# Attention scores contracted over 100 and 102 array rows in place of 126 and 128

## The chip, the cores and the metric

The kernel runs on one NeuronCore of a Trainium2 chip. The metric is the device time of one execution in microseconds (us). The engines are TensorE (PE, with its weight loads shown apart as PEld), VectorE (DVE), ScalarE (ACT), GpSimd (POOL) and SyncE (SP), which here only issues DMAs.

## The reference

The input is x of shape (16, 512, 256). One layer is computed: block-sparse attention, then a mixture of experts with a dense branch and a gate.

```
x = x + layernorm(attention(layernorm(x)))
    q, k, v = x Wq' + bq, x Wk' + bk, x Wv' + bv          # 16 heads of 16 features
    8 blocks of 64 tokens; each query block meets only some key blocks:
    blocks 0 and 7 meet all; 1 meets 0,1,2,7; 6 meets 0,5,6,7; the others 0, own +-1, 7
    context = softmax(q k' / 4) v over the blocks that are met
x = x + layernorm(ffn(layernorm(x)))
    xn = layernorm(z) * gamma + beta;  abel = gelu(xn A + a)
    top 2 of 8 experts by xn G + g:  moe = sum share_e * (gelu(xn W1_e + b1_e) W2_e + b2_e)
    moe = moe expm(g0) expm(g1) expm(g2);  gate = sigmoid([abel, moe] c + c0)
    ffn(z) = z + abel (1 - gate) + moe gate
```

## The kernel before

The program has three parts that run one after the other: `front` (projections, attention, the first layer norms, routing, matrix exponentials), `experts` (the routed expert products) and `last` (gate, mix, last layer norm). The change lies in `front`.

`front` is a software pipeline over the 16 batches of 512 tokens. Step s projects and takes row maxima for batch s, runs scores, exponentials and the product with v for batch s-1, normalizes the context of batch s-2 and routes batch s-3. All engines walk through the same steps; each engine's order is written out by hand (a few first and last steps unrolled, the middle ones in a loop of two), and semaphores tie them together. Within a step PE, DVE and ACT go through twelve "quads" of four units each.

The scores are computed with more than the plain product of q and k in one matmul. For each head there is a stack of rows for q (`qst`) and one for k (`kst`), both bfloat16, one stack row to one SBUF partition and so to one row of the TensorE array:

- rows 0 to 95: six groups of 16 features. q and k are each split into three bfloat16 parts (SyncE writes the parts to `split_spill` in HBM and reads them back as `w<-split_spill`, L532 and L540); the six groups are the products of parts that matter.
- rows 96 to 99: four mask rows (1 in q against -1e30 in k), so that a block pair that must not meet is driven down.
- two rows with the maximum of each query as two bfloat16 parts in q (`mrow`), against -1 in k, so that the second score matmul gives score minus maximum. They are rows `MAX_ROW` and `MAX_ROW + 1`.

Before the change `MAX_ROW` is 126. The rows 100 to 125 are zero in both stacks. The maxima's matmuls (`max_unit`, L723) contract over rows 0 to 125, since the maximum is not known yet; five matmuls for each of 16 heads, 80 a batch, into the four PSUM banks `work`, which DVE reduces with `reduce_max` (L1126). At the end of a step PE transposes the maxima (`turn_max`, L733), ACT and DVE make `mrow` from them, and SyncE writes it into the two rows of `qst` with 8 DMAs of one row each (L604). In the next step `score_unit` (L743) contracts over all 128 rows, 96 matmuls a batch into the two banks `scT`, which ACT turns into `pexp` by an exponential (L956); `pv_quad` (L760) multiplies with v. The wait for the written maxima stands ahead of the first score unit of a batch.

The mask rows, the zero rows and the -1 rows come from two host arrays, `qrows` and `krows`, loaded once (L514, L515) and cast by DVE into the four stacks (two buffers of q and k) at the start (L1082). They stay there for the whole of `front`; only rows 0 to 95 and the two maxima rows are written again for each batch.

The stacks of q and k lie in memory that later holds the expert weights.

Of the kernel before, what the change touches and what calls it, by code (L numbers as in the profile page):

```python
# [24 lines left out]
P = 128  # L25
EPS = 1e-5
HEADS, DH, BLK = 16, 16, 64
# [23 lines left out]
NGRP = len(Q_PART)  # L51
MASK_ROW = NGRP * DH
N_MASK = 4
N_MAX = 2
MAX_ROW = P - N_MAX
K_SCORE = MAX_ROW
K_EXP = MAX_ROW + N_MAX
BIG = 1e30
# [16 lines left out]
def constants():  # L75


    import numpy as np

    q = np.zeros((K_EXP - MASK_ROW, 8 * BLK), np.float32)  # L80
    k = np.zeros((K_EXP - MASK_ROW, 8 * BLK), np.float32)
    for r, (left, right) in enumerate(HOLES):
        for pos, blk in enumerate(ORDER):
            cols = slice(pos * BLK, (pos + 1) * BLK)
            if blk in left:
                q[r, cols] = 1.0
            if blk in right:
                k[r, cols] = -BIG
    k[MAX_ROW - MASK_ROW:] = -1.0
    return q, k, np.eye(P, dtype=np.float32)  # L90


# [50 lines left out]
def wait(eng, s, value):  # L143

    if not isinstance(value, int) or value > 0:
        eng.wait_ge(s, value)
# [65 lines left out]
def front(nc, outer, a, z, kept, w1, w2, b1, b2):  # L212
# [7 lines left out]
    with ctx:  # L220
        def sb(name, shape, dt=F32):
            return ctx.enter_context(nc.sbuf_tensor(name, shape, dt))
# [32 lines left out]
        mx = sb("mx", [P, NT * HEADS])  # L255
        mrow = sb("mrow", [NT * HEADS, N_MAX, P], BF16)
        pexp = sb("pexp", [P, NPB, S])
# [220 lines left out]
        def full(eng, s, w, what):  # L478

            eng.wait_ge(w_full[w], upto(s, w, what) + 1)  # L480
# [27 lines left out]
        def _(sp):  # L508
# [51 lines left out]
            def step(s, par, i):  # L560
# [38 lines left out]
                if here(s, 0):  # L599
                    freed(sp, s, 0, "turn")  # L600
                    for t in range(NT):
                        for part in range(N_MAX):
                            r = MAX_ROW + part
                            sp.dma_start(qst[par][r:r + 1, :, t * P:(t + 1) * P],  # L604
# [38 lines left out]
        def _(pe):  # L643
# [91 lines left out]
            def score_unit(b, par, q, n):  # L735
# [3 lines left out]
                if q == 0 and n == 0:  # L739
                    pe.wait_ge(s_mrow, (b + 1) * NT * N_MAX * 16)  # L740
                wait(pe, s_exp, u - 1)
# [168 lines left out]
        def _(act):  # L910
# [19 lines left out]
            def first_max(b):  # L930
                full(act, b, 0, "turn")
                wait(act, s_mrow, b * NT * N_MAX * 16)
                nc.scalar.copy(mrow[:, 0, :], work[0][0:NT * HEADS, 0:P]).then_inc(s_m1, 1)
# [1043 lines left out]
```

## Time and profile before

| | us |
|---|---|
| median of 3 runs (lowest, highest) | 2000.01 (1998.09, 2002.51) |
| profiled execution, its own time | 2002.51 |
| its span from first to last instruction | 2000.7 |
| PE busy | 1591.1 (80%) |
| DVE busy | 1223.5 (61%) |
| ACT busy | 928.4 (46%) |
| POOL busy | 707.2 (35%) |

The profile counts a matmul as busy from its start to a modelled end, so that short matmuls that follow each other with gaps still show a high share. The granted clock of TensorE is given as a share of full speed: it has two levels, 1.00 (2.4 GHz) and 0.50 (1.2 GHz), and a value between them is a stretch with some time at each. A stretch with a granted clock of c spent a share 2 x (1 - c) of its time at 1.2 GHz. The pipeline's steps run from about 105 us (end of step 0) to 1219 us, the expert products from about 1362 to 1898 us, and `last` after that.

### The profile page before, as it was taken

The page shows a single profiled execution, that of the slowest core. Times are in us where ns is not written, and L with a number is a line of the kernel's source. Part 1 is how long each engine was busy: PE and PEld are TensorE (multiplying, and loading weights), DVE is VectorE, ACT ScalarE, POOL GpSimd, SP SyncE. Part 2 cuts the span into 40 slices and gives each one's busy share as a digit, 9 for nine tenths or more (in the row PEclk, how much of TensorE's full clock was granted, in tenths as well). Part 3 has the DMA queues.
Part 4 walks back from the last instruction along what each step waited for, and adds up shares of the span by engine and source line. Part 5 has one row for each costly group of instructions (what it writes and reads, how often), then busy time and mean ns, then how long its engine had stood idle before and what let it go on. Part 6 is the DMA issues. An engine that isn't in the chain of part 4 may idle for free. (4 is left out here: it accounts for less than half of the span.)

```text
span 2000.7 us, 35686 instructions
## 1 busy us (share of the span) xinstructions
PE 1591.1 (80%) x10365; PEld 1075.6 (54%) x10430; DVE 1223.5 (61%) x3633; ACT 928.4 (46%) x1788; POOL 707.2 (35%) x716
## 2 busy tenths in 40 slices
PE   3878888887887887887888887747999999999800
PEld 2534444444444444444444444536888888888700
DVE  6746765765765765765756755333565656565367
ACT  1045655655655655655656657412333333333234
POOL 1011223413413413314324313432445444444457
PEclk9889999999999998999999999978999999999955
DMA  3453256256265355364365351564665665566477
GB/s 118 78 107 83 55 124 134 82 126 144 72 127 118 89 137 112 81 146 105 90 148 101 82 138 66 167 204 104 139 137 97 142 135 113 123 135 119 49 257 253
DMA packets 185576, 241.78 MB, mean 121 GB/s; under 512 B 24584, under 2 KB 156048, under 8 KB 185296
## 3 DMA queue, kind: packets, MB, share of 16 engines
q1 hardware_dynamic: 158544, 203.58, 40.2%
q0 software_dynamic: 26880, 36.33, 10.9%
q8 instruction: 76, 1.25, 0.3%
q14 instruction: 76, 0.62, 0.1%
HBM read 133.40 MB, written 105.91 MB: 120 GB/s over the span
## 5 line engine op out<-in xcount | busy, mean ns | idle before, releaser
L956 ACT ACTIVATE pexp<-scT 128x512 f32<-128x512 f32 x768 | 440.6, 599 | 366.0 <-PE scT L743 323.7
L1126 DVE TENSOR_REDUCE mx<-work 128x1 f32<-128x320 f32 (+2 forms) x1024 | 493.3, 549 | 60.1 <-PE work L723 57.8
L1600 POOL DMA_INDIRECT y_rows<-rows_add,row_of x144 | 227.0, 1576 | 294.6 <-DMA y_rows<-rows_add,row_of 210.0
L723 PE MATMUL work<-w 126*128 126x320 bf16 (+4 forms) x1280 | 268.0, 302 | 60.3 <-DVE mx L1126 26.6
L743 PE MATMUL scT<-w 128*128 128x192 bf16 (+3 forms) x1472 | 258.8, 274 | 62.8 <-ACT pexp L956 56.9
L1632 PE MATMUL h_ps<-inT,w1c 128*128 128x256 f32 x1152 | 262.1, 381 | 2.4 <-DVE inT L1684 2.4
L1645 PE MATMUL o_ps<-w,hT 128*128 x1152 | 260.4, 379 | 0.0
L1632 PEld LDWEIGHTS h_ps<-inT,w1c 128*128 128x128 f32 x1152 | 219.7, 191 | 33.1 <-issue 3.1
L743 PEld LDWEIGHTS scT<-w 128*128 128x128 bf16 x1536 | 125.6, 98 | 205.4 <-ACT pexp L956 141.6
L1575 ACT ACTIVATE rows_add<-rows_out,row_share 128x257 f32<-128x257 f32 x144 | 65.6, 503 | 355.2 <-DVE rows_out L1700 256.5
L1645 PEld LDWEIGHTS o_ps<-w,hT 128*128 128x128 f32 x1152 | 213.4, 190 | 26.1
L1399 POOL DMA_INDIRECT z_rows<-z,to_row x128 | 125.6, 981 | 239.3 <-DVE to_row L1221 118.4
L723 PEld LDWEIGHTS work<-w 126*128 126x128 bf16 x1280 | 110.4, 98 | 162.1 <-DVE mx L1126 78.0
L1378 POOL TENSOR_TENSOR split<-resid,split 128x512 bf16<-128x512 f32 x64 | 73.5, 1158 | 248.9 <-ACT split L928 248.9
L1693 DVE TENSOR_TENSOR rows_out<-o_ps,b 128x512 f32<-128x512 f32 x72 | 49.9, 693 | 158.6 <-PE o_ps L1645 158.6
L700 PE MATMUL work<-xnT,wqkv 128*128 128x512 f32 x256 | 131.2, 662 | 10.1 <-issue 9.4
L1386 POOL TENSOR_TENSOR x<-x,ctxn 128x256 f32<-128x256 f32 x64 | 46.5, 728 | 245.2 <-ACT ctxn L947 245.2
L1567 ACT ACTIVATE hT<-h_ps,b1c 128x256 f32<-128x256 f32 x288 | 112.3, 463 | 38.0 <-PE h_ps L1632 38.0
L1110 DVE SCALAR_TENSOR_TENSOR resid<-work,bqk_sb,split 128x512 f32<-128x512 f32 x64 | 47.7, 750 | 109.2 <-ACT split L923 89.8
L1137 DVE RECIPROCAL rden<-turn 128x16 f32<-128x16 f32 x64 | 15.8, 247 | 151.4 <-PE turn L775 151.4
L760 PE MATMUL pv<-pexp,vaug 128*32 128x192 f32 (+3 forms) x1536 | 105.4, 393 | 1.2 <-ACT pexp L956 0.9
L760 PE MATMUL pv<-pexp,b 128*32 128x192 f32 (+3 forms) x1536 | 104.7, 392 | 0.0
(173 smaller groups left out, 2172.2 us busy)
## 6 DMA issues: line engine op xcount, KB each, us to landing
w<-split_spill SPq DMA_DIRECT2D x384, 128.0 KB, 5.9
split_spill<-split SPq DMA_DIRECT2D x64, 384.0 KB, 4.7
rows_in<-z_rows SPq DMA_DIRECT2D x72, 265.0 KB, 4.7
y_rows<-pre SPq DMA_DIRECT2D x16, 514.0 KB, 6.6
y<-y_rows SPq DMA_DIRECT2D x16, 514.0 KB, 6.1
x_rows<-x SPq DMA_DIRECT2D x16, 512.0 KB, 2.7
abel_rows<-pre SPq DMA_DIRECT2D x16, 512.0 KB, 5.5
abel_in<-abel_rows SPq DMA_DIRECT2D x16, 512.0 KB, 4.5
```

What stands on the lines that cost most here:

```text
L700: ins = nc.tensor.matmul(work[w][:, :], wqkv[:, k, col:col + P], xnT[:, k, :], start=(k == 0), stop=(k == KC - 1))
L723: ins = nc.tensor.matmul(work[t][:, at:at + hi - lo], tile(qst[par][0:K_SCORE, h, :], t), kst[par][0:K_SCORE, h, lo:hi], start=True, stop= ...
L743: ins = nc.tensor.matmul(scT[n % 2][:, at:at + hi - lo], tile(kst[par][0:K_EXP, h, :], t), qst[par][0:K_EXP, h, lo:hi], start=True, stop=True)
L760: ins = nc.tensor.matmul(pv[32 * n:32 * n + 32, lo:hi], vaug[par][:, t, h, :], pexp[:, (q * GROUP + n) % NPB, at:at + hi - lo], start=(c = ...
L956: nc.scalar.activation(pexp[:, (q * GROUP + n) % NPB, :], scT[n % 2][:, :], ACT.Exp, scale=DH ** -0.5).then_inc(s_exp, 1)
L1126: nc.vector.reduce_max(mx[:, c:c + 1], work[t][:, 0:n], AX_X).then_inc(w_free[t], 1)
L1378: nc.gpsimd.tensor_tensor(split[:, m, 2, :], resid[:, m % 2, :], split[:, m, 1, :], ALU.subtract).then_inc(s_split, 1)
L1399: pool.indirect_dma_start(kept.z_rows, bass.IndirectOffsetOnAxis(ap=idx, axis=0), zb[bp][:, j, :], None).then_inc(g_scat[bp], 16)
L1567: nc.scalar.activation(hT[par][:, f, :], h_ps[par][:, f * RT:(f + 1) * RT], ACT.Gelu, bias=b1c[par][:, f:f + 1]).then_inc(e_hT, 1)
L1600: pool.indirect_dma_start(kept.y_rows, bass.IndirectOffsetOnAxis(ap=row_of[n][:, r:r + 1], axis=0), rows_add[n % 2][:, r, :], None, comput ...
L1632: ins = nc.tensor.matmul(h_ps[par][:, f * RT:(f + 1) * RT], w1c[par][:, k, f * P:(f + 1) * P], inT[par][:, k, :], start=(k == 0), stop=(k ...
L1645: ins = nc.tensor.matmul(o_ps[par][:, r * D:(r + 1) * D], hT[par][:, f, r * P:(r + 1) * P], w2[:, bass.ds(e, 1), f, :].rearrange("p o d -> ...
```

## The change

`MAX_ROW` becomes `MASK_ROW + N_MASK`, which is 100. The rows of the maxima follow directly on the mask rows, and the 26 zero rows are gone. `K_SCORE` (the contraction of the maxima's matmuls) goes from 126 to 100 and `K_EXP` (that of the score matmuls) from 128 to 102. The host arrays `qrows` and `krows` shrink from 32 rows to 6, and with them the two loads and the four casts at the start.

```
-MAX_ROW = P - N_MAX                                   # 126
+MAX_ROW = MASK_ROW + N_MASK                           # 100
 K_SCORE = MAX_ROW
 K_EXP = MAX_ROW + N_MAX

-    q = np.zeros((K_EXP - MASK_ROW, 8 * BLK), np.float32)
-    k = np.zeros((K_EXP - MASK_ROW, 8 * BLK), np.float32)
+    q = np.zeros((N_MASK + N_MAX, 8 * BLK), np.float32)
+    k = np.zeros((N_MASK + N_MAX, 8 * BLK), np.float32)
...
-    k[MAX_ROW - MASK_ROW:] = -1.0
+    k[N_MASK:] = -1.0
```

No instruction is added, removed or moved on any engine: the five engines' lists are the same before and after. Only the number of partitions changes in the matmuls of L723 and L743 and their weight loads, in the casts of L1082 and the loads of L514 and L515, and the destination partitions (126 and 127 before, 100 and 101 now) in the DMAs of L604.

## Rows read from the trace of the kernel before

**Rows 1.** The span and the mean granted clock.

```profile
core 0: 2000.7 us, clock 0.941
```

**Rows 2.** Stages: stretch, its length, busy us and count by engine, granted clock, DMA.

```profile
0.00:105.10 105.10, 65.96 (x261) 41.38 (x262) 70.95 (x123) 14.10 (x24) 7.34 (x12) 0.92 0.40 93
105.10:1218.70 1113.60, 908.21 (x6920) 508.12 (x6981) 732.02 (x2036) 647.48 (x1150) 337.52 (x358) 0.97 0.48 109
...
1362.00:1898.00 536.00, 530.49 (x2588) 466.39 (x2588) 304.61 (x1020) 171.23 (x432) 244.00 (x212) 1.00 0.57 117
```

**Rows 3.** The page's slices of 50 us each: granted clock in tenths of full speed.

```profile
PEclk9889999999999998999999999978999999999955
```

**Rows 4.** What PE waited for, 105 to 1219 us: total, times, longest.

```profile
PE scT L743 <- ACT pexp L956: 54.4, 80, 2.0
...
PE work L723 <- DVE mx L1126: 24.4, 34, 1.1
```

**Rows 5.** Groups by shape, whole span: matmuls and weight loads of L723 and L743.

```profile
L743 PE MATMUL scT<-w 128*128 128x192 bf16 x768 | 155.6, 250 | 13.3 <-ACT pexp L956 13.1
L723 PE MATMUL work<-w 126*128 126x512 bf16 x256 | 100.0, 391 | 8.4 <-DVE mx L1126 4.1 <-DVE gE L1102 1.9 <-ACT gET L987 0.6
...
L743 PE MATMUL scT<-w 128*128 128x512 bf16 x192 | 74.9, 391 | 42.2 <-ACT pexp L956 36.8 <-DMA w<-mrow 2.4
...
L723 PE MATMUL work<-w 126*128 126x192 bf16 x256 | 63.9, 250 | 0.0
...
L743 PEld LDWEIGHTS scT<-w 128*128 128x128 bf16 x1536 | 125.6, 98 | 205.4 <-ACT pexp L956 141.6 <-issue 35.4 <-DMA w<-mrow 2.4
L723 PEld LDWEIGHTS work<-w 126*128 126x128 bf16 x1280 | 110.4, 98 | 162.1 <-DVE mx L1126 78.0 <-DVE pre L1156 23.1 <-issue 11.1
```

**Rows 6.** L723, then L743, in the pipeline: busy us of PE and of PEld, clock, DMA.

```profile
105.00:1219.00 1114.00, 244.64 (x1200) 103.07 (x1200) 0.97 0.48 109
...
105.00:1219.00 1114.00, 242.68 (x1380) 118.69 (x1440) 0.97 0.48 109
```

**Rows 7.** The timeline at the start: start, length, what, idle before it.

```profile
10.37 17.44 DVE L1082 CAST w<-resid 32x8192 bf16<-32x8192 f32 x4 [1.09 <-DMA resid<-in_krows]
```

**Rows 8.** DMA issues: KB each, median us from issue to landing.

```profile
w<-mrow SPq DMA_DIRECT2D x128, 4.0 KB, 1.7
...
resid<-in_krows SPq DMA_DIRECT2D x1, 64.0 KB, 4.4
bqk_sb<-in_bqk SPq DMA_DIRECT2D x1, 2.0 KB, 4.3
```

**Rows 9.** Single whole steps of the pipeline, as in rows 2.

```profile
463.50:537.00 73.50, 60.29 (x463) 33.39 (x467) 49.15 (x141) 45.27 (x80) 24.18 (x27) 0.95 0.49 117
689.00:764.10 75.10, 61.66 (x474) 35.35 (x479) 50.89 (x144) 43.90 (x77) 24.60 (x27) 1.00 0.44 114
764.10:842.20 78.10, 61.86 (x463) 34.11 (x467) 49.15 (x141) 45.07 (x80) 24.53 (x27) 0.93 0.52 110
842.20:918.60 76.40, 63.17 (x474) 36.05 (x479) 50.89 (x144) 43.91 (x77) 24.63 (x27) 0.98 0.46 112
1071.20:1141.80 70.60, 57.18 (x463) 31.92 (x467) 48.86 (x141) 45.05 (x80) 24.94 (x27) 1.00 0.55 113
```

**Rows 10.** Three stretches with a like busy share of PE, as in rows 2.

```profile
70.00:105.00 35.00, 27.12 (x106) 10.79 (x104) 31.71 (x67) 4.68 (x9) 0.00 (x0) 0.77 0.01 1
600.00:650.00 50.00, 37.22 (x274) 20.61 (x275) 28.45 (x77) 28.08 (x47) 18.61 (x19) 0.97 0.59 118
1200.00:1250.00 50.00, 38.67 (x371) 21.36 (x374) 29.12 (x96) 35.18 (x63) 19.50 (x22) 1.00 0.20 65
```

**Rows 11.** One visit to the lower clock within a step, as in rows 2.

```profile
573.40:576.80 3.40, 1.87 (x9) 0.95 (x9) 3.40 (x8) 1.28 (x3) 0.00 (x0) 1.00 0.71 229
576.80:580.20 3.40, 3.40 (x13) 2.58 (x12) 0.60 (x2) 0.07 (x1) 0.00 (x0) 0.50 0.00 0
580.20:583.60 3.40, 3.28 (x35) 1.91 (x34) 2.65 (x7) 3.39 (x7) 1.70 (x3) 1.00 0.00 0
```

## The prediction

> **What bounds the kernel now.** I read the clock line of the core first, then the stages, then the waits of PE inside the pipeline, and last single steps and short stretches. The mean granted clock is 0.941 [rows 1]; much of what is missing lies where PE has nothing to do (the last two slices, 0.5) [rows 3]. The pipeline, which holds every matmul that the change touches, takes 1113.6 us, with PE busy for 908.2, DVE for 732.0 and ACT for 647.5, at a granted clock of 0.97 [rows 2]. No engine is full there. PE walks a fixed order and alternates between waiting for ACT to free a score bank (54.4 us) and for DVE to free a bank of the maxima (24.4 us) [rows 4], while those two wait for PE's next matmul. In such a chain of short hand-overs the time of a matmul is partly on the path: if PE is slower, part of it is hidden under ACT and DVE and part is not. The experts (536 us, PE busy 530 of them, clock 1.00 [rows 2]) hold no matmul that the change touches.
>
> **The change, part by part.** No instruction moves, so the sum is of five things that could each take another time.
>
> 1. Streaming of the 1280 matmuls of L723 and the 1536 of L743 (of which the trace recorded a few per cent less). Here I have two contraction depths side by side: with 126 rows 512 columns take 391 ns and with 128 rows 391 ns; 192 columns take 250 and 250 ns [rows 5]. The time goes by columns. From 126 to 128 is a small step, and 100 is not shown; but if the time went in proportion to the rows, those two pairs would differ by 1.6% (6 and 4 ns) and they differ by less than 1. Value taken: 0 us. As bounds: below, in proportion, the two lines' busy time shrinks by a fifth; with 487 us of busy time in the pipeline [rows 6] and half of PE's time on the path (item 5), 0.2 x 487 x 0.5 is 49 us. I leave that end outside the range, since the pair above excludes proportion. Above: 0.
>
> 2. Their weight loads: 98 ns at 126 rows and 98 ns at 128 [rows 5]. Value 0. [...]
>
> 3. The four casts at the start: 17.44 us together for 32 partitions, 8192 elements in each partition [rows 7]. The elements in a partition stay 8192, only the partitions fall from 32 to 6. An engine works on its partitions side by side, as the 192 columns of rows over 126 and 128 partitions did for PE [rows 5], so I take 0; the bound below would be the 17.44 us, in proportion 14.2 us saved, for which nothing speaks.
>
> 4. The loads. `krows` is the last of the constants, and the casts waited 1.09 us for it; it took 4.4 us for 64 KB, and a load of 2 KB issued close by took 4.3 [rows 7, 8]. 12 KB will take between these: 0.1 us gained, 1.09 at most, since the casts then wait for nothing. The casts lead to PE's first matmul, so this is on the path: -0.1 us. The maxima rows' 128 DMAs keep size and form (4 KB, 1.7 us to landing) and only go to other partitions. PE waited for them 2.4 us in the whole span [rows 5], once; projections and transposes of the next step cover the rest. Value 0. If each landed twice as late, that would still be within the cover; without the cover it would be 16 x 1.7 = 27 us, for which no row speaks.
>
> [...]
>
> The price of time at the lower clock comes from whole steps, compared in pairs with the same instruction counts [rows 9]. Steps with 463 matmuls: 70.6 us at 1.00; 73.5 at 0.95, which is 7.35 us at the lower clock; 78.1 at 0.93, 10.9 us. That is 2.9/7.35 = 0.39 and 7.5/10.9 = 0.69. Steps with 474: 75.1 at 1.00, 76.4 at 0.98 (3.06 us): 0.42. I take 0.5 us of span for each us at 1.2 GHz; the rest is hidden.
>
> How much more time? Now 0.97 over 1113.6 us is a share of 0.06, 67 us. Ends: no more at all (rows don't count), and the clock of the stretch with nothing but such matmuls, 0.77, a share of 0.46, 512 us, which is 445 more and costs 222 us. The mix of a normal step is far from that stretch, and nearest to the worst whole step, 0.93, a share of 0.14. I take this for all steps: 156 us, 89 more, and 89 x 0.5 = 45 us.
>
> Outside the pipeline nothing is due. From 70 to 105 us the clock can fall to 0.5 throughout at little cost, since DVE was busy 31.7 of the 35 us [rows 10] and sets the pace there.
>
> The sum against the profiled execution (2002.5 us): 2002.5 - 0.1 + 45 = 2047. It lies 2.5 us above the median of the runs, so against the median: 2045 us.
>
> **Rivals.**
>
> A. Rows don't count in the clock, and the time stays. For it: all durations are equal at 126 and 128 rows [rows 5], and an idle row of zeros changes no result and no wait. Against it: only that busy time alone doesn't explain [rows 10], which columns could explain as well as rows. The time: 2000.0 - 0.1 (to -1.1) = 1999 to 2000, ending at no change. [...]
>
> B. Faster, by the falls landing elsewhere. The steps are not alike though their work is: 70.6 against 78.1 us [rows 9]. If the slightly earlier start or a shifted phase spares a third of the 67 us at the lower clock, 22 x 0.5 = 11 us go, and the time is 1989. For it: the spread among equal steps. Against it: the three runs lie within 4.4 us of each other, so such shifts nearly average out, and nothing in the change removes a wait.
>
> C. Rows count, and the fall feeds itself. At the lower clock the matmuls of 100 rows fill the array's time but still count for less, so that the clock comes back late, not at the next chance as in [rows 11]. Half of the way to the stretch of 0.77, a share of 0.23: 256 us, 189 more, 95 us: 2095. Against it: each step begins with float32 projections over 128 rows, which would bring the clock back.
>
> **How the numbers follow.** A difference of over 0.2% (4 us) is about what a measurement of this kernel can tell from none. Chances: rows count 0.57, of which 0.48 for a cost between 2005 and 2095 us around the forecast and 0.09 for more (C); A 0.32; B 0.11. Slower is the sum of the first two, same is A, faster is B. The likeliest is the forecast of 2045. Its own range is 2010 (price 0.39, a share of 0.08) to 2095. As A holds a third, the range for all must take it in: 1997 to 2095, which leaves out B and the far part of C, two in ten. I weigh "rows count" a little above the half since the clock in [rows 10] goes by the kind of matmul and not by busy time.
>
> **What would show it.** Item 1 and 2: the same mean ns for each shape at full clock with 100 and 102 in place of 126 and 128. Item 3: the casts' 17.4 us again. Item 4: the casts start at 10.3 us, as before (10.37) or 0.1 us earlier. Item 5: the granted clock of 105 to 1219 us (now 0.97) at about 0.93, steps of 75 to 81 us, the fall again behind stretches with waits but now in nearly each step, and the experts' 536 us unchanged. A clock of 0.97 with the same steps would show that rows don't count, and the forecast wrong; a clock of 0.93 with an unchanged time would show the price wrong; shorter matmuls at 1.00 would show item 1 wrong.

## The result, and the profile after

The changed kernel takes 2011.02 us (median of 6 runs, 2005.75 to 2012.77), the kernel before 1997.94 us over its 6 runs beside it (1996.07 to 2002.51). The ratio is 1.0059 with a 95% interval of 1.0043 to 1.0076: 0.6% slower, clear of noise. The direction was forecast and the size was not: 13 us were lost, where 45 were forecast.

The profiled execution took 2014.5 us, with a span of 2012.7 us and a mean granted clock of 0.932, where [rows 1] have 2000.7 and 0.941. These are the stages of the changed kernel, in the columns of [rows 2] (stretch, its length, busy us and count of PE, PEld, DVE, ACT and POOL, granted clock, DMA share, GB/s):

```profile
0.00:105.00 105.00, 66.97 (x261) 41.64 (x262) 70.97 (x123) 14.14 (x24) 7.33 (x12) 0.91 0.40 92
105.00:1228.00 1123.00, 923.09 (x6980) 512.79 (x6980) 733.12 (x2036) 648.91 (x1150) 337.86 (x358) 0.96 0.50 108
```

The pipeline, between the first and the last transpose of the maxima, went from 1113.6 to 1123.0 us. That is 9.4 of the 12.0 us by which the spans differ; the rest (2.6 us) is spread over the other stages. The expert products, from the start of the first to the end of the last, took 531.7 us before and 532.9 after. The pipeline's clock went from 0.97 to 0.96. Counted from the events of the granted clock, the time at 0.50 in it is 68.9 us before and 89.7 us after. That is 21 us more, and 9.4 / 21 = 0.45 us of span for each of them. No profile gives this clock in GHz: in all 14 traces it has the two levels 1.00 and 0.50. What the traces show beside it is the rate of the columns. In the kernel before, the next matmul starts at the earliest 215 ns behind a maxima's matmul of 512 columns at 1.00, and 426 ns behind one at 0.50; that is 2.4 and 1.2 columns a ns, and the 2.4 and 1.2 GHz of the text ahead of the result stand for no more than that.

Single whole steps of the changed kernel, against [rows 9]:

```profile
467.10:540.90 73.80, 60.80 (x467) 33.77 (x467) 49.17 (x141) 45.37 (x80) 24.30 (x27) 0.95 0.51 116
692.50:770.80 78.30, 65.28 (x478) 37.22 (x478) 51.16 (x144) 43.88 (x77) 24.69 (x27) 0.96 0.44 109
847.60:924.20 76.60, 63.59 (x479) 36.42 (x479) 51.04 (x144) 44.00 (x77) 24.67 (x27) 0.98 0.47 112
1077.80:1149.70 71.90, 59.06 (x466) 32.55 (x467) 48.85 (x141) 45.16 (x80) 24.95 (x27) 0.98 0.53 111
```

The same step at an equal clock takes nearly an equal time: 73.5 us at 0.95 before and 73.8 at 0.95 after, 76.4 and 76.6 at 0.98. The two steps that ran wholly at full clock before and no longer do (689 to 764 us: 75.1 us at 1.00, now 78.3 at 0.96; 1071 to 1142: 70.6 at 1.00, now 71.9 at 0.98) are where 4.5 us of the 9.4 went. The first step is another 2.9 us (105 to 173 us: 67.5 us at 0.94, now 70.4 at 0.90); the other twelve, between 1.3 us shorter and 1.9 us longer, make up the rest. The matmuls did not move. Here are the stretches from 240 to 317 us, a step at full clock in both kernels and the first microseconds of the next, by shape, first after (L742, L722) and then before (L743, L723). The figures behind the bar are busy us and mean ns:

```profile
L742 PE MATMUL scT<-w 102*128 102x192 bf16 x52 | 10.4, 247 | 0.8 <-ACT pexp L955 0.8
L722 PE MATMUL work<-w 100*128 100x512 bf16 x17 | 6.5, 382 | 0.5 <-DVE gE L1101 0.2 <-DVE mx L1125 0.2
```

```profile
L743 PE MATMUL scT<-w 128*128 128x192 bf16 x48 | 9.6, 247 | 0.8 <-ACT pexp L956 0.8
L723 PE MATMUL work<-w 126*128 126x512 bf16 x16 | 6.1, 382 | 0.5 <-DVE gE L1102 0.2 <-DVE mx L1126 0.2
```

At the start the constants land earlier and the four casts take the same 17.4 us together. The group's line for the casts of the changed kernel (L1081: shortest, median and longest in ns, first and last start):

```profile
L1081 DVE CAST w<-resid x4: 4415/4416/4423, 10.0 to 23.0; 6x8192 bf16<-6x8192 f32 x4
```

The first cast starts at 9.98 us; before it started at 10.37 [rows 7].

### The profile page after: what moved, and what is told of

Its sections match the earlier page's. It is cut to its first block and busy times, and to the rows that moved or that the text cites. A ratio compares the mean times of both kernels' runs of the same rounds, so it can differ in the third digit from the quotient of the medians.

```text
span 2012.7 us, 35750 instructions
## 1 busy us (share of the span) xinstructions
PE 1611.6 (80%) x10429; PEld 1082.7 (54%) x10430; DVE 1223.7 (61%) x3633; ACT 930.7 (46%) x1788; POOL 707.1 (35%) x716
## 5 line engine op out<-in xcount | busy, mean ns | idle before, releaser
L1125 DVE TENSOR_REDUCE mx<-work 128x1 f32<-128x320 f32 (+2 forms) x1024 | 493.9, 551 | 67.5 <-PE work L722 65.6
L742 PE MATMUL scT<-w 102*128 102x192 bf16 (+3 forms) x1536 | 278.8, 280 | 54.6 <-ACT pexp L955 53.7
L722 PE MATMUL work<-w 100*128 100x320 bf16 (+4 forms) x1280 | 270.4, 306 | 62.4 <-DVE mx L1125 26.6
L742 PEld LDWEIGHTS scT<-w 102*128 102x128 bf16 x1536 | 127.1, 99 | 207.5 <-ACT pexp L955 140.7
L722 PEld LDWEIGHTS work<-w 100*128 100x128 bf16 x1280 | 111.6, 99 | 165.2 <-DVE mx L1125 78.6
L1377 POOL TENSOR_TENSOR split<-resid,split 128x512 bf16<-128x512 f32 x64 | 73.5, 1159 | 250.0 <-ACT split L927 250.0
```

The lines of the kernel that those rows point to most:

```text
L722: ins = nc.tensor.matmul(work[t][:, at:at + hi - lo], tile(qst[par][0:K_SCORE, h, :], t), kst[par][0:K_SCORE, h, lo:hi], start=True, stop= ...
L742: ins = nc.tensor.matmul(scT[n % 2][:, at:at + hi - lo], tile(kst[par][0:K_EXP, h, :], t), qst[par][0:K_EXP, h, lo:hi], start=True, stop=True)
L1125: nc.vector.reduce_max(mx[:, c:c + 1], work[t][:, 0:n], AX_X).then_inc(w_free[t], 1)
L1377: nc.gpsimd.tensor_tensor(split[:, m, 2, :], resid[:, m % 2, :], split[:, m, 1, :], ALU.subtract).then_inc(s_split, 1)
```

## The experiments

Three theories stood. R: the rows switched on in the array count in what holds the clock, zero data or not. S: the earlier start only shifts where the clock falls. D: the maxima's rows cost more at partitions 100 and 101. Each kernel was timed in five rounds beside the kernel before on the same chip; ratios are against that, with 95% intervals.

**Maxima's matmuls alone over 100 rows.** The layout of before is kept, and with it the sums.

```
-K_SCORE = MAX_ROW
+K_SCORE = MASK_ROW + N_MASK      # MAX_ROW stays 126, K_EXP 128
```

> The layout of the kernel before (maxima rows at 126 and 127, zero rows 100 to 125), but the maxima's matmuls contract over 100 rows only; the score matmuls stay at 128. The sums are the same numbers, since the rows left out are zero. Theory R (rows switched on in the array count in what holds the clock): the maxima's matmuls are half of the affected busy time, so about half of the change's loss of 13 us, 4 to 9 us slower than before, and a granted clock between 0.941 and 0.932. Theory D (the cost comes from writing and reading the maxima rows at other partitions) and theory S (the cost comes from the shifted start, through where the clock falls): no difference from before, within 3 us.

Measured: 2003.1 us against 1996.58, ratio 1.0030 (1.0011 to 1.0050). This kernel has neither the shifted start nor the moved rows, and is slower by 6 us. That would be nearly half of the change, but the next kernel and the one over 96 rows further down, with almost the same maxima's matmuls, show 1.0010 and 1.0020: the share of these matmuls is small and not well measured.

**The same with the maxima's rows at 100 and 101.**

```
-MAX_ROW = P - N_MAX
+MAX_ROW = MASK_ROW + N_MASK
 K_SCORE = MAX_ROW
-K_EXP = MAX_ROW + N_MAX
+K_EXP = P                        # rows 102 to 127 zero
...
-    k[MAX_ROW - MASK_ROW:] = -1.0
+    k[MAX_ROW - MASK_ROW:MAX_ROW - MASK_ROW + N_MAX] = -1.0
```

> The maxima rows at 100 and 101 as in the change, the maxima's matmuls over 100 rows, but the score matmuls over all 128 rows with rows 102 to 127 zero. Against the kernel with the maxima rows at 126 and 127 and the same contractions (e1_maxima_100) only the place of the two rows differs. Theory R: the same time as that one within 3 us. Theory D: the whole loss of 13 us is here already. Theory S: the time of before.

Measured: 1998.42 us, ratio 1.0010 (0.9992 to 1.0027). It is no slower than the one with the rows at 126 and 127, so D is out: the whole loss should have been here. The two medians are 4.7 us apart, where theory R allowed 3, but their intervals overlap. From here to the changed kernel only the score matmuls go from 128 rows to 102 (and the start by 0.4 us), and the ratio goes from 1.0010 to 1.0059 or more; so the larger part seems to lie with the score matmuls, though the intervals allow halves.

**A much larger dose: 32 rows in the maxima's matmuls.**

```
-K_SCORE = MAX_ROW
+K_SCORE = 2 * DH
```

> As the kernel before, but the maxima's matmuls contract over 32 rows: only the first two of the six groups, no mask rows, so the subtracted number is nearly the maximum and not exactly. Theory R: 94 rows fewer in each of these matmuls in place of 26, so a much larger fall: granted clock of the pipeline 0.90 or below (0.97 before), and at 0.46 us per us at the lower clock 30 to 100 us slower than before. The matmuls themselves keep their mean ns at full clock. Theory that the time of a matmul goes with rows: shorter, and the kernel faster than before. Theories D and S: no difference.

Measured: 2137.62 us, ratio 1.072 (1.0673 to 1.0766). That is 141 us slower, more than the 30 to 100 expected, with less work in the array and the same list of instructions. The pipeline of this kernel, and 20 us out of one of its steps:

```profile
105.80:1349.50 1243.70, 1086.47 (x6981) 532.51 (x6981) 741.14 (x2036) 651.08 (x1150) 337.88 (x358) 0.85 0.46 97
```

```profile
580.00:600.00 20.00, 20.00 (x104) 8.18 (x103) 11.17 (x31) 7.55 (x14) 4.21 (x5) 0.50 0.08 28
```

The first line is a clock of 0.85 against 0.97 [rows 2] and a pipeline of 1243.7 against 1113.6 us. In the second PE counts as busy for 20.00 of 20.00 us and is granted 0.50 for all of them. In the kernel before, PE busy for 3.40 of 3.40 us was followed by full clock [rows 11]. What PE does in these 20 us, in order of time (start, length, line, shapes):

```profile
583.05 1.94 PE L760 MATMUL pv<-pexp,vaug 128*32 128x320 f32 x16
584.92 0.61 PE L743 MATMUL scT<-w 128*128 128x192 bf16 x3
585.46 1.03 PE L723 MATMUL work<-w 32*128 32x384 bf16 x4
586.42 0.61 PE L743 MATMUL scT<-w 128*128 128x192 bf16 x3
586.96 0.60 PE L723 MATMUL work<-w 32*128 32x512 bf16 x1
```

The profile shows no gap between the matmuls, and those of L723 in their midst switch on only a quarter of the rows. Where this kernel does run at full clock, the profile gives its matmuls the same length (here 625 to 650 us, 380 ns for 32 rows x 512 columns, against 382 above):

```profile
L723 PE MATMUL work<-w 32*128 32x512 bf16 x4 | 1.5, 380 | 0.0
```

But the length of a matmul isn't all that counts; its start can come later. Here is the same piece of work at full clock, first in the kernel before and then in the kernel over 64 rows, which comes further down:

```profile
886.80 0.40 PE L743 MATMUL scT<-w 128*128 128x192 bf16 x3
887.03 0.68 PE L723 MATMUL work<-w 126*128 126x512 bf16 x4
887.55 0.39 PE L743 MATMUL scT<-w 128*128 128x192 bf16 x3
```

```profile
915.52 0.40 PE L743 MATMUL scT<-w 128*128 128x192 bf16 x3
915.85 0.69 PE L723 MATMUL work<-w 64*128 64x512 bf16 x4
916.47 0.40 PE L743 MATMUL scT<-w 128*128 128x192 bf16 x3
```

The four maxima's matmuls start 0.23 us behind the scores in the first and 0.33 in the second, and the next scores 0.52 and 0.62 us behind them. Each change between a score matmul over 128 rows and a maxima's matmul over 64 costs about 0.1 us. The profile counts it as busy time: in the pipeline PE is busy for 908 us before and for 970 with 64 rows. From single starts at full clock: from a score matmul of 192 columns to the maxima's matmul behind it the median is 82 ns with 126, 100 and 96 rows, and 178 ns with 64, 36 and 32 rows. The trace of each of these kernels has 574 such changes, in both directions together. So a contraction over 100 or 96 rows costs nothing by itself here, but one over 64 or fewer among matmuls over 128 does: this experiment mixes fewer rows with later starts, and so it can't tell alone what held the clock down.

Busy time as the profile counts it doesn't keep the clock up here: it is 20.00 of 20.00 us at a granted clock of 0.50. The weight loads hardly change with the rows: over whole kernels a load took 98 ns at 126 and 128 rows, 99 at 100 and 102, and 100 at 32.

**The changed kernel with the old start.**

```
+K_HOST = P
...
-    q = np.zeros((N_MASK + N_MAX, 8 * BLK), np.float32)
+    q = np.zeros((K_HOST - MASK_ROW, 8 * BLK), np.float32)
...
-            sp.dma_start(rows_sb[MASK_ROW:K_EXP, 0, :], a["qrows"])...
+            sp.dma_start(rows_sb[MASK_ROW:K_HOST, 0, :], a["qrows"])...
```

The array for k, its load and the four casts are widened in the same way.

> The changed kernel (contraction over 100 and 102 rows, maxima rows at 100 and 101), but with the loads and casts of the start over 32 partitions as before, so that the start is not 0.4 us earlier. Theory R: as slow as the changed kernel, 10 to 16 us above before. Theory S: the time of before within 3 us.

Measured: 2009.64 us, ratio 1.0067 (1.0043 to 1.0091). As slow as the change, so S is out too.

This run and the second one make the cleanest pair of the study. Both have the maxima's rows at 100 and 101, the maxima's matmuls over 100 rows and the old start, and both ran beside the same kernel before. Their instructions differ only in the score matmuls: 128 rows, of which 26 are zero, against 102. The times are 1998.42 and 2009.64 us, the ratios 1.0010 (0.9992 to 1.0027) and 1.0067 (1.0043 to 1.0091). The matmuls start at the same distance at full clock (82 ns from a score matmul of 192 columns to the next maxima's matmul in both), and the time at 0.50, as a mean of the timed runs, goes from 237 to 262 us. So fewer rows cost time through the clock. Whether it is the rows of the matmul or those of its weight load that count, no run separates.

**How the cost grows with the rows left out.** Three more depths of the maxima's matmuls, each with one line changed as above (`K_SCORE = 96`, `64`, `36`).

> As the kernel before, but the maxima's matmuls contract over 96 rows: the mask rows are left out, so the subtracted number can be above the maximum of the met keys. It is four rows fewer than in the run with 100 (2003.1 us against 1996.6, ratio 1.003), and three blocks of 32 rows of the array in place of four. If the clock counts rows one by one: 1.003 to 1.006, a continuation of 100 rows. If it counts blocks of 32 rows: a jump, since 100 rows would have counted as 128 and could have cost nothing by the clock: 1.010 or more here.

> As before, the maxima's matmuls over 64 rows (four of the six groups, no mask rows). With 100 rows the ratio was 1.003, with 32 rows 1.072. If the cost goes straight with the rows left out (0.072 for 94), 62 rows fewer cost 0.047: 2091 us. If it is bent, because stretches have a margin over what holds the clock and only few are used up at first, it lies near 1.02 to 1.035. I expect the bent one.

> As before, the maxima's matmuls over 36 rows (32 features' rows and 4 of the next group). If rows are counted one by one: nearly the time of 32 rows, ratio 1.063 to 1.072. If blocks of 32 rows are counted: the time of 64 rows, whatever that is.

| rows in L723 | ratio (95%) | timed runs: more at 0.50, more time | one execution: at 0.50 in the pipeline | its pipeline |
|---|---|---|---|---|
| 126 (before) | 1 | | 68.9 | 1113.6 |
| 100 | 1.0030 (1.0011 to 1.0050) | 22, 5 | 52.5 | 1107.4 |
| 96 | 1.0020 (0.9999 to 1.0041) | 20, 4 | 55.5 | 1109.9 |
| 64 | 1.0195 (1.0166 to 1.0223) | 52, 40 | 106.7 | 1151.7 |
| 36 | 1.0456 (1.0423 to 1.0489) | 205, 92 | 240.6 | 1199.7 |
| 32 | 1.0720 (1.0673 to 1.0766) | 346, 142 | 369.1 | 1243.7 |

All times are in us. The third column compares the means of the runs behind the ratio with those of the kernel before beside them. The last two are of one profiled execution each, and that of 100 rows was one of its kernel's fastest (1996.92 us against a median of 2003.1), so small differences there say nothing.

The kernels over 64, 36 and 32 rows all have the later starts. With 64 rows they are a good part of the loss. Here are two of its steps, to be set against those of the changed kernel with the same clock (78.30 us at 0.96 and 71.90 at 0.98, above):

```profile
712.30:791.70 79.40, 67.70 (x475) 35.82 (x479) 51.32 (x144) 43.88 (x77) 24.68 (x27) 0.96 0.45 108
1105.60:1179.30 73.70, 61.86 (x463) 31.58 (x467) 49.12 (x141) 45.44 (x80) 24.98 (x27) 0.98 0.55 109
```

They are 1.1 and 1.8 us longer. An estimate from these two for 15 steps is 16 to 27 us of the 40. So between 96 and 64 rows the clock is not the only cause, and whether the later starts also lower it stays open.

Among 64, 36 and 32 rows the starts are equal (178 ns at full clock in all three), so there only the rows differ. From 64 to 36 the time at 0.50 grows from 52 to 205 us above that of the kernel before. Two things follow. There is no jump between 100 and 96 rows (ratios 1.0030 and 1.0020), and 36 rows are not like 64 (1.0456 and 1.0195): what holds the clock doesn't go by blocks of 32 rows. And the curve is bent, as I expected: the first 26 to 30 rows left out bring some 20 us more at 0.50, the 28 from 64 to 36 bring 153. The ratio at 64 rows, 1.0195, lies just under the 1.02 to 1.035 expected, and the later starts are in it.

With 36 rows neither forecast came true (1.063 to 1.072 for rows one by one, the time of 64 rows for blocks). That 32 rows cost some 50 us more than 36 was not expected by either theory. What shows is that in the profiled execution with 32 rows the clock stayed low for four whole stretches of 55 to 65 us, and with 36 rows for one of 68; why the step is that steep I leave open.

**Work in place of a wait.** PE waited for DVE's last maxima ahead of each transpose of the maxima, with the last product with v queued behind it. The order is turned:

```
+                if attend:
+                    pv_quad(s - 1, 1 - par, QUADS - 1)
                 if proj:
                     turn_max(s)
-                if attend:
-                    pv_quad(s - 1, 1 - par, QUADS - 1)
```

> The kernel before with the last product with v of a step put ahead of the transpose of the maxima on PE. In the step that ends at 464 us PE waited 1.85 us for DVE's last maxima ahead of that transpose, with 1.2 us of the product queued behind it. With the order turned, real work of some 0.9 us fills this wait. Expected on any theory of the clock: 16 x 0.9 = up to 14 us faster as far as PE's order is on the path. If work in the array also holds the clock, the falls at the start of a step (4 to 5 of the 19 in the pipeline) go too, with 0.46 x 3.4 us each, 7 us: 1975 to 1985 us in all. A rival: the maxima's rows are written later and the next step's first scores wait for them, no gain.

Measured: 1982.45 us against 1999.01, ratio 0.9930 (0.9908 to 0.9953), and again on another chip, with the next three:

> The kernel before with the last product with v ahead of the transpose of the maxima once more, as the base for the changed kernel in the same order: 0.991 to 0.995 of before.

1986.05 us against 1995.67, ratio 0.9943 (0.9920 to 0.9967). It beats both kernels. The transposes' wait, in the kernel before and in this one (group, busy us and mean ns, idle before them):

```profile
L733 PE MATMUL work<-ident_sb,mx 128*64 128x128 f32 x16 | 4.5, 278 | 27.4 <-DVE mx L1126 27.4
```

```profile
L733 PE MATMUL work<-ident_sb,mx 128*64 128x128 f32 x16 | 4.5, 278 | 5.9 <-DVE mx L1126 5.7
```

Of 27.4 us of waiting 5.9 are left, so 21.5 us of it were filled with work, and 10 to 17 us came off. The clock had little part in it: the mean time at 0.50 over the timed runs (from each run's span and mean clock, the last stage without matmuls included) was 224 us on the second chip, against 225 for the kernel before beside it, and 219 against 226 on the first. The two profiled executions show less in the pipeline (41.0 and 38.2 us against 68.9), but they are single ones. The part of my expectation that rested on the falls, 7 us, was not borne out.

**The change in the turned order, and the change again.** Same chip as the last one.

> The changed kernel (100 and 102 rows) with the last product with v ahead of the transpose of the maxima. If the change's cost is spread over all falls of the clock: 0.6% above the padded kernel with the same order, 0.999 of before. If a good part of it lay in the falls at the start of a step, which this order fills: less than 0.4% above that kernel.

> The changed kernel once more, beside the other three on one chip, to have its ratio next to theirs: 1.004 to 1.008 of before.

Measured: the change again 2009.61 us, ratio 1.0068 (1.0043 to 1.0093). In the turned order 1986.47 us, ratio 0.9953 (0.9928 to 0.9978), against 0.9943 for the padded kernel in that order. So the change costs 0.7% in the old order and 0.1% in the new, where the intervals allow up to some 0.4%. Here too the runs' mean clocks go along: 36 us more at 0.50 by the change in the old order (261 against 225), 13 in the new (237 against 224). So what fewer rows cost depends on the order of the work around them. That it depends on how many stretches are near to losing the clock is my reading; no run shows it directly.

**A second order turned.** The projections of v ahead of the score unit of their slot, on top of the first.

```
-                        if attend:
-                            score_unit(s - 1, 1 - par, q, n)
                         if n in (1, 2) and proj and q < V_QUADS:
                             project_v(s, 2 * q + n - 1)
+                        if attend:
+                            score_unit(s - 1, 1 - par, q, n)
```

> The kernel before with two orders turned on PE: the last product with v ahead of the transpose of the maxima (which alone measured 0.993 of before), and each of the four projections of v ahead of the score unit in whose slot it stands, so that a projection fills the wait of about 2 us for the first exponential of a step. Expected: 16 x 0.8 us at the most more, 0.987 to 0.993 of before. A rival: the exponentials are the later side there, and the score matmul that now comes 0.9 us later delays them: 0.993 to 1.000.

Measured: 1981.98 us, ratio 0.9924 (0.9896 to 0.9952). Not told apart from 0.9943 with the first order alone.

## Why the prediction was right or wrong

- Item 1, streaming time at 0 us: right. At full clock 382 ns at 100 and at 126 rows, 247 at 102 and 128, and 380 at 32. The starts agree too, at 100 and 102 rows as at 126 and 128 (82 ns apart); the item would not have held for 64 rows or fewer.
- Item 2, weight loads at 0: right, 99 ns at 100 and 102 rows over the whole changed kernel, against 98 [rows 5], and 97 ns for all four depths in a step at full clock.
- Item 3, the casts at 0: right, 4 x 4.416 us again, over 6 partitions as over 32.
- Item 4, the loads: 0.39 us earlier (9.98 against 10.37), where 0.1 was taken and 1.09 was the bound. It doesn't reach the first transpose of the maxima in any way that can be told (105.0 us against 105.1). The moved maxima's rows cost nothing that can be told, as the second experiment shows.
- Item 5, the cause: right in that rows count, and now shown rather than argued. Two kernels that differ only in 26 zero rows of the score matmuls differ by 11 us, with equal starts at full clock and more time at 0.50 (262 against 237 us) for the one without them. Rival A (rows don't count) fell by this pair, and rival B, faster, didn't happen. That the loss isn't the shifted start is shown by the run with the old start.
- Item 5, "what PE did before decides": one stretch stood for this, and the whole trace of the kernel before bears it out in part. In the pipeline the clock's events last 3.41 us or a multiple of it. Cut into such pieces, it has 16 falls, and in the 3.41 us ahead of each PE was busy for 11 to 56%; in the 269 other pieces at 1.00 the median is 86%. But 16 of these had 56% or less as well, and the clock stayed up. It came back 16 times, behind pieces with PE busy for 82 to 100%, and stayed low three times, behind 65, 75 and 82%. With 32 rows the four longest falls have PE busy for 224.7 of 228.6 us, 98%, all at 0.50. So a low busy share stands ahead of each of these falls, and busy time alone doesn't decide. That float32 products work the array longer for each instruction agrees with the lengths at full clock: 605 ns for 512 columns (L760), against 384 in bfloat16 (L743), in the kernel before from 240 to 317 us. That the clock follows the work in the array is still my reading; the runs show that rows count in it, and not by how much each.
- Item 5, the price of a us at 0.50, taken as 0.5: somewhat high. Over 60 timed runs of the kernel before the time rises by 0.43 us for each us at the lower clock; the pair of profiles gives 0.45, and the timed runs of the change against those of before 13 / 37 = 0.35. The 0.69 that drew the value up came from unlike steps: it set the step of 764 to 842 us (78.1 us at 0.93) against that of 1071 to 1142 (70.6 at 1.00). In the kernel with the maxima's matmuls over 100 rows the first of these takes 75.2 us at 0.98 and the other 70.5 at 1.00, so they differ by more than their clock. The kernels over 64 rows or fewer give no price, since their later starts are in the time.
- Item 5, how much more time at 0.50, taken as 89 us: this is the step that failed. The pair of profiles shows 21 us, and over all timed runs it is 37 (13 runs of the change at a mean of 261 us, 60 of before at 224). I had put every step at the clock of the worst step I could see, 0.93, since it was "nearest" between two far ends; that is 156 us over 15 steps, some 10 us in each. The changed kernel's steps have 0 to 15 us and 6 in the mean: it has 20 falls of the clock within the pipeline, where the kernel before has 16. No row said that all steps would go to the worst one's clock. The bent row of doses says the same: a small dose brings little more time at 0.50 (20 and 22 us for 96 and 100 rows), a large one much more (346 for 32). My reading is that a stretch falls only where it was already close to losing the clock, and most of the pipeline had room to spare; this is not shown. With 37 us and 0.43 the term would have been 16 us, against 13 measured.
- Rival C (the fall feeds itself, 2095 us) is not the change. The kernel with 32 rows has what it describes, four stretches of 55 to 65 us at 0.50 with PE busy for 98% of them, though whether the fall feeds itself there or the later starts do it isn't separated. In the changed kernel's pipeline no fall lasts longer than 10.2 us.

So the cause was right, and its size was off by a factor of 2.4 in the extra time and by 1.2 to 1.4 in the price.

## What to carry to other kernels

A matmul over fewer rows was not quicker here (382 ns for 512 columns over 100 rows and over 126), and it did less to keep TensorE's clock up (0.50 for 262 us, against 237 with the score matmuls filled to 128); those zero rows took no time of their own (247 ns for 192 columns over 102 rows and over 128) and were worth 0.6%. With still fewer rows, look at starts and not at lengths: here 64 rows or fewer among score matmuls over 128 cost about 0.1 us at each change, which the profile's busy time hides. When a term is "more time at the lower clock", don't give every step the clock of the worst one, and take the price from runs of one kernel, or of one and the same step, that differ in clock. Before that, look for waits on PE with independent work queued behind them: two blocks of code exchanged brought as much as the padding (ratio 0.9943), and made the padding matter less (0.1% in place of 0.7%).

## What the runs showed of the hardware that was not expected

- Rows of zeros count for the clock: with 26 of them in the score matmuls the ratio was 1.0010, without them 1.0067. Whether they count as much as rows with data, no run shows.
- TensorE counted as busy for 20.00 of 20.00 us at a granted clock of 0.50, with matmuls over 32 rows among the full ones.
- At full clock a maxima's matmul starts 82 ns behind a score matmul of 192 columns with 96 rows or more, and 178 ns behind it with 64 or fewer, at the same length in the profile.
- 32 rows cost some 50 us more than 36 (ratios 1.0720 and 1.0456), while 96 and 100 can't be told apart (1.0020 and 1.0030). The steepness at the low end is open.
